# A fused cross-attention and six-layer local-attention kernel: 32-row spreading matmuls, softmax denominators shared with GpSimd, and a new order of steps on four engines

## The chip, the cores and the metric

The kernel runs on one core of one Trainium2 chip. The metric is device time of that core, in microseconds: the median of several executions.

## What is computed

A batch of 8 sequences of 256 tokens with 128 features. First comes one gated cross attention with 16 heads of 8 features, then a stack of six layers (local attention with 16 heads of 64, windows of 32 that see themselves and the window before, and a gated feed-forward block). The reference, cut to what matters here:

```
x = x + tanh(g_xattn) * xattn(layernorm(x), ctx, ctx)     # 16 heads of 8
y = layernorm(x)
for i in range(6):
    q, k, v = split(shift_tokens(y) @ Wqkv[i])            # 16 heads of 64
    q = l2norm(q) * q_scale ; k = l2norm(k) * k_scale     # norms over 64
    q, k = rotary(q), rotary(k)
    sim = 8 * q @ k2.T, masked                            # 32 queries, 64 keys
    attn = softmax(sim)                                   # max, exp, sum, divide
    y = (attn @ v2) @ Wo[i] + y
    y = ffn(shift_tokens(y)) + y                          # LN, W1, a*gelu(gate), W2
x = x + tanh(g_ffn) * y
```

## The kernel before

Every engine has its own program, written by hand, and waits on semaphores. There are two large stages.

The **cross attention** (`cross`, `cross_body`) is pipelined over the 8 sequences: body b does the projections and row maxima of sequence b (X1), the scores, exponentials and weighing of sequence b-1 (X2), and the output of b-2 (X3). On TensorE `row_scores(n)` makes scores of which VectorE takes the maxima (L673, 16 in a body, two PSUM banks in turn), `scores(s)` makes the transposed scores of two heads for ScalarE's exponentials (L478, `exps`), and `weigh(q, bank)` multiplies them with the values (bank 6) or sums them (bank 7). `weigh(q, ...)` needs the first 4q+4 exponentials, `scores(s)` the first 2s-2. VectorE's reciprocal L631 begins what it does after `weigh(3, 7)`; it comes once in each body.

The **six layers** (`pipeline`, `passes`) make 48 passes, one for each layer and sequence, and overlap three of them: part A of a pass (projection, squares, rotation, norms, values) runs beside part Bh of the pass before (scores, softmax, weighing, output projection) and part F of the one before that (feed-forward). Each engine goes through a written list of steps, and `share` picks those that a pass has. The letters are:

- TensorE (`PE_PLAN`): k project (L982, two products of 128x128 by 256 each, banks 0 and 1 in turn), g head_sums (L994), V values (L1018), R spread (L1006), S score (L1033, L1042), T turn_weights (L1055), W weigh (L1072), U turn_outputs (L1085), O project_out (L1126), F ffn (L1092 to L1116).
- ScalarE (`ACT_PLAN`): s squares (L548), n norms, v values out of PSUM (L561), x exponentials (L565), t and u evacuations (L568, L571), F feed-forward.
- VectorE (`DVE_PLAN`): c and d rotation products (L788, L791), n and N norms, H the normed heads (L799), X maxima (L804), D subtraction (L809), Z denominators (L815, L817), Y division (L823), e residual (L828), f and F feed-forward.
- GpSimd (`POOL_PLAN`): A and F shifted copies (L441, or L440 as an addition in the first two passes of a layer), m four accumulating DMAs each (L461) that add the rotated halves of four units.

fp32 products are recorded as two instructions each. `spread` turns 32 rows of norms, kept in three bf16 parts in `n_parts`, into a 128-row pattern for one pair of units. It uses all 128 rows of `rselb`, of which only one quarter of 32 rows is not zero for a unit. R0 to R7 use banks 0 and 1 in turn, and step R(n) waits for H(n-2). The 16 units are spread over the row quarters by u % 4.

Of the kernel before, what the change touches and what calls it, by code (L numbers as in the profile page):

```python
# [16 lines left out]
ALU = mybir.AluOpType  # L17
# [25 lines left out]

def shape_constants():
# [34 lines left out]
    for u in range(UNITS):  # L79
        for c in range(3):  # L80
            rsel[32 * (u % 4) + 8 * c + 2 * (u // 4) + p // D, u, p] = 256
# [19 lines left out]
def gated_flamingo(nc, x, ctx_in, xw, xvec, wn, wo, w1, w2, vec, c_rot, c_sel, c_rsel, c_onehot, out):  # L101
    with ExitStack() as st:
# [33 lines left out]
        def view(cols, *shape, dt=F32):  # L136
# [51 lines left out]
        v2 = view(4 * 2 * 512, 4, 2, 512)  # L188
        on = view(2 * 2 * 512, 2, 8, 2 * D)
# [49 lines left out]
        chain, nchain, nmid = sem("chain"), sem("nchain"), sem("nmid")  # L239
# [31 lines left out]
            S0 F1 k0 k1 S1 k2 F2 k3 T0 T1 k4 g1 W0 W1 k5 T2 k6 U0 T3 k7 W2 W3 g3 V0 V1 V2 V3 U1 O0 F4 O1 U2 U3  # L271
            R0 O2 O3 R1 F5 R2 O4 R3 O5 F6 R4 R5 O6 O7 F7 R6 R7""".split()]
        ACT_PLAN = [(x_[0], int(x_[1:])) for x_ in """
            s0 F1 s1 x0 s2 s3 t0 t1 s4 x1 s5 t2 s6 F2 t3 s7 u0 v0 F3 v1 n0 v2 u1 v3 F4 u2 u3 F5""".split()]
        DVE_PLAN = [(x_[0], int(x_[1:])) for x_ in """
            X0 X1 D0 D1 c0 d0 c1 d1 X2 X3 c2 d2 D2 c3 D3 d3 Z0 c4 d4 Y0 c5 d5 c6 f0 f1 d6 f2 c7 d7 n0 f3 Z1 Y1
            N1 N2 N3 N4 N5 N6 H0 H1 F5 H2 H3 F6 H4 e0 H5 H6 H7 F7""".split()]
        POOL_PLAN = [(x_[0], int(x_[1:])) for x_ in """
            A0 F0 m0 m1 m2 m3""".split()]
# [123 lines left out]
        def _(eng):  # L403
            eng.memset(vpad, 0.0).then_inc(zero, 1)
# [32 lines left out]
            def body(b, it, l, A, Bh, F, first):  # L437
# [5 lines left out]
                for kind, i in share(POOL_PLAN, A, Bh, F, "Am", "", "F"):  # L443
                    if kind == "A":
                        if not first:
                            eng.wait_ge(fx, it + (1 - B) + FREE)
                        eng.wait_ge(vp, it * 4 + FREE)
                        for rows, off in ((slice(0, 64), 1), (slice(64, P), 0)):
                            copy(sT[rows, :].rearrange("p (a t) -> p a t", a=1), xs[rows, seq(b, 0), off:off + T], rows).then_inc(shifted, 1)
                    if kind == "F":  # L450
                        eng.wait_ge(fmean, it - 2 + FREE)
                        eng.wait_ge(x_d, it - 1 + FREE)
                        for rows, off in ((slice(0, 64), 1), (slice(64, P), 0)):
                            copy(s2[rows, :].rearrange("p (a t) -> p a t", a=1), xs[rows, seq(b, 2), off:off + T], rows).then_inc(fsh, 1)
                    if kind == "m":
# [9 lines left out]
        def _(eng):  # L465
# [75 lines left out]
            def body(b, it, l, A, Bh, F, first):  # L541
                for kind, i in share(ACT_PLAN, A, Bh, F, "snv", "xtu", "F"):
                    if kind == "s":
                        two = slice(2 * (i % 4), 2 * (i % 4) + 2)
                        eng.wait_ge(proj, it * PAIRS + (i + 1))
                        if i >= 4:
                            eng.wait_ge(sums, it * 2 + 1)
# [55 lines left out]
        def _(eng):  # L603
# [114 lines left out]
            def body(b, it, l, A, Bh, F, first):  # L718
# [54 lines left out]
                for kind, i in share(DVE_PLAN, A, Bh, F, "cdnNH", "XDZYe", "Ff"):  # L773
                    if kind == "n":
                        eng.wait_ge(sums, it * 2 + 2)
# [36 lines left out]
                    if kind == "Z":  # L812
                        eng.wait_ge(ex_d, it * 2 + (i - 1))
                        w = pr_[:, i, :, :].rearrange("p g (r k) -> p (g r) k", r=2)
                        eng.tensor_reduce(den[:, i, :], w, AX.X, ALU.add).then_inc(den_s, 1)  # L815
# [23 lines left out]
        def _(eng):  # L839
# [4 lines left out]
            def cross_body(b, X1, X2, X3):  # L844
# [85 lines left out]
                if X3:  # L930
                    eng.wait_ge(xo_d, b - 1)
                    eng.matmul(ps[:, 7, 0:T], xw_sb[:, 3, :], xo2, start=True, stop=True).then_inc(xwo, 1)
                if X1:
# [5 lines left out]
                if X2:  # L939
                    weigh(0, 6)  # L940
                    weigh(0, 7)
                    scores(3)
                between = ((scores, 4), (weigh, 1, 6), (weigh, 1, 7), (scores, 5), (scores, 6), (weigh, 2, 6), (weigh, 2, 7), (scores, 7))
                for n, (step, *which) in enumerate(between):
                    if X1:
                        row_scores(2 * n, 2 * n + 2)
                    if X2:
                        step(*which)
# [22 lines left out]
            def body(it, A, Bh, F):  # L971
# [13 lines left out]
                def head_sums(g):  # L985
# [5 lines left out]
                    for n in range(4 * g - 4, 4 * g + 4):  # L991
                        u = ORDER[n]
                        q = u % 4
                        mm = eng.matmul(ps[32 * q:32 * q + 32, 2, 0:T], sumsel[:, u // 4, :], sq[:, n % 8, :],  # L994
# [195 lines left out]
```

## Time and profile before

| | us |
|---|---|
| median of 3 executions | 2010.08 |
| lowest and highest | 2009.19, 2016.03 |
| profiled execution, its own time | 2009.19 |
| profiled execution, span of the instructions | 2007.4 |
| cross attention and the layer norm behind it | about the first 284 |
| steady pass of the six layers | 34.60 |

The span runs from the first to the last instruction of one profiled execution. Engines are named as the profile has them: PE is TensorE (PEld its weight loads), DVE is VectorE, ACT is ScalarE, POOL is GpSimd, SP is SyncE. An L with a number is a line of the kernel. In a timeline row the first number is the start, the second the time from the start to the end of the group, and what stands in brackets is the idle time ahead of it with what ended it. Matmul ends are modelled, so the distance between two starts says more of TensorE than a duration.

### The profile page before, as it was taken

The numbers are of one execution on the slowest core, as the hardware profiler recorded it, in microseconds if no ns is written. First come the engines' busy times: TensorE is split into PE (matmuls) and PEld (weight loads), VectorE is DVE, ScalarE is ACT, GpSimd is POOL, SyncE is SP. The second block draws the span as 40 slices with busy tenths as digits, with TensorE's granted clock in tenths as the row PEclk, the third lists the DMA queues.
The fourth block names the chain that finished last, engine by engine and source line by source line (L and its number), as shares of the span: only waits on it lengthen the run. The fifth ranks groups of instructions, "written<-read, shape, count | busy, mean of one in ns | idle before, by whom it ended". The sixth has DMA issues, their size and how long they took to land.

```text
span 2007.4 us, 84438 instructions
## 1 busy us (share of the span) xinstructions
PE 1871.5 (93%) x35408; PEld 1307.7 (65%) x35408; DVE 1683.7 (84%) x3092; ACT 1040.4 (52%) x1879; POOL 721.9 (36%) x1039
## 2 busy tenths in 40 slices
PE   6888858999999999999999999999999999999996
PEld 3444425767676776767677676767677676767774
DVE  4566467989999898989989898989989899998983
ACT  2444423565645555565555556564555555555554
POOL 1000023443435344443535344343534444353530
PEclk9899978999999999999999999999999999999997
DMA  2001016564656556565646566465655556565650
GB/s 68 12 5 63 0 23 100 79 103 70 115 97 103 89 84 97 104 100 92 97 81 97 104 110 103 70 98 104 102 100 83 97 75 118 102 96 82 89 91 22
DMA packets 73332, 166.87 MB, mean 83 GB/s; under 512 B 16592, under 2 KB 23504, under 8 KB 72400
## 3 DMA queue, kind: packets, MB, share of 16 engines
q0 software_dynamic: 36864, 100.71, 38.0%
q1 hardware_dynamic: 36432, 65.68, 12.7%
q8 instruction: 23, 0.38, 0.1%
q14 instruction: 13, 0.11, 0.0%
HBM read 20.57 MB, written 1.05 MB: 11 GB/s over the span
## 4 chain that ended last, share of the span: by engine, by line
PE 45%; DVE 31%; issue 9%; ACT 2%; DVEq 0%; ACTq 0%
DVE big L791 8%; PE ps L1126 8%; PE ps L1018 7%; DVE big L788 6%; PE ps L1092 6%; PE ps L1006 4%; DVE big L809 4%; DVE top L804 4%; PE ps L1072 4%; PE ps L1116 3%; PE ps L982 3%; PE ps L1085 3%; DVE big L823 3%; DVE den L815 3%; PE ps L1042 3%
## 5 line engine op out<-in xcount | busy, mean ns | idle before, releaser
L461 POOL DMA_DIRECT2D big<-big x768 | 604.1, 1246 | 554.3 <-DVE big L791 531.0
L548 ACT ACTIVATE big<-ps 128x512 f32<-128x512 f32 x384 | 229.3, 597 | 607.7 <-PE ps L982 543.7
L982 PE MATMUL ps<-big,wn_sb 128*128 128x256 f32 x1536 | 415.2, 399 | 22.1 <-issue 14.9
L982 PEld LDWEIGHTS ps<-big,wn_sb 128*128 128x128 f32 x1536 | 274.7, 191 | 81.9 <-DVE big L791 20.6
L799 DVE TENSOR_TENSOR big<-big,ps 128x512 f32<-128x512 f32 x384 | 253.5, 681 | 65.6 <-PE ps L1006 65.3
L788 DVE TENSOR_TENSOR big<-ps,tab 128x512 f32<-128x512 f32 x384 | 259.6, 676 | 9.2 <-ACT big L548 9.2
L791 DVE TENSOR_TENSOR big<-ps,tab 128x512 f32<-128x512 f32 x384 | 261.2, 680 | 0.0
L1126 PE MATMUL ps<-big,wo_sb 128*128 128x256 f32 x768 | 213.3, 380 | 1.1 <-issue 1.1
L1018 PE MATMUL ps<-wn_sb,big 128*64 128x512 f32 x768 | 183.6, 611 | 0.3 <-issue 0.3
L441 POOL COPY big<-xs 64x256 f32 x144 | 66.2, 460 | 315.6 <-DVE xs L828 298.9
L561 ACT ACTIVATE big<-ps 128x512 f32<-128x512 f32 x192 | 112.8, 588 | 114.3 <-PE ps L1018 114.3
L1092 PE MATMUL ps<-big,w_sb 128*128 128x256 f32 (+1 forms) x576 | 155.8, 394 | 6.0 <-ACT big L583 3.6
L1072 PEld LDWEIGHTS ps<-big 64*32 64x32 f32 x12288 | 129.5, 105 | 39.6 <-issue 39.4
L1072 PE MATMUL ps<-big 64*32 64x64 f32 x12288 | 145.3, 225 | 3.9 <-issue 2.8
L1006 PE MATMUL ps<-big,rselb 128*128 128x256 bf16 x768 | 134.2, 276 | 10.3 <-DVE big L735 8.4
L1042 PEld LDWEIGHTS ps<-big 64*32 64x32 f32 x12288 | 138.7, 105 | 3.4 <-issue 0.2
L804 DVE TENSOR_REDUCE top<-ps 128x8 f32<-128x512 f32 x192 | 123.2, 683 | 20.4 <-PE ps L1042 19.5
L1042 PE MATMUL ps<-big 64*32 64x64 f32 (+1 forms) x12288 | 139.5, 222 | 0.0
L1126 PEld LDWEIGHTS ps<-big,wo_sb 128*128 128x128 f32 x768 | 127.6, 191 | 11.0 <-issue 1.3
L823 DVE TENSOR_TENSOR big<-ps,rinv 128x512 f32<-128x512 f32 x192 | 123.2, 684 | 7.0 <-PE ps L1072 2.0
L1085 PEld LDWEIGHTS ps<-sel,big 128*128 128x128 f32 x768 | 85.6, 141 | 65.8 <-issue 38.3
L809 DVE TENSOR_TENSOR big<-ps,top 128x512 f32<-128x512 f32 x192 | 126.6, 681 | 0.0
(144 smaller groups left out, 2816.5 us busy)
## 6 DMA issues: line engine op xcount, KB each, us to landing
big<-big POOLq DMA_DIRECT2D x768, 128.0 KB, 4.4
big<-big SPq DMA_DIRECT2D x96, 256.0 KB, 4.1
big<-big SPq DMA_DIRECT2D x96, 192.0 KB, 4.3
wn_sb<-in_wn SPq DMA_DIRECT2D x6, 1024.0 KB, 7.3
wn_sb<-in_wn SPq DMA_DIRECT2D x6, 512.0 KB, 5.4
wo_sb<-in_wo SPq DMA_DIRECT2D x6, 512.0 KB
w_sb<-in_w SPq DMA_DIRECT2D x6, 341.0 KB, 3.0
w_sb<-in_w SPq DMA_DIRECT2D x6, 192.0 KB, 3.3
```

What stands on the lines that cost most here:

```text
L461: eng.dma_start(rot[to:to + 32, at:at + 4, :], src[32 * r:32 * r + 32], accum_op=ALU.add).then_inc(added[i], 16)
L548: eng.activation(sq[:, two, :], ps[:, i % 2, :].rearrange("p (a t) -> p a t", a=2), ACT.Square).then_inc(sq_d, 1)
L788: eng.tensor_tensor(rot[:, ORDER[2 * i]:ORDER[2 * i] + 2, :], bank, tab[:, 2 * k:2 * k + 1, :].to_broadcast((P, 2, T)), ALU.mult)
L791: eng.tensor_tensor(qs[:, 2 * i:2 * i + 2, :], bank, tab[:, 2 * k + 1:2 * k + 2, :].to_broadcast((P, 2, T)), ALU.mult).then_inc(rot_d, 1)
L799: eng.tensor_tensor(hat[:, two, :], rot[:, two, :], ps[:, i % 2, :].rearrange("p (a t) -> p a t", a=2), ALU.mult).then_inc(hat_d, 1)
L982: mm = eng.matmul(ps[:, k % 2, a * T:a * T + T], wn_sb[:, u * P:u * P + P], sT, start=True, stop=True)
L1006: mm = eng.matmul(ps[:, n % 2, a * T:a * T + T], rselb[:, 2 * HATS[n] + a, :], n_parts, start=True, stop=True)
L1018: mm = eng.matmul(ps[64 * r:64 * r + 64, j % 2, :], sT[:, 64 * j:64 * j + 64], wv[:, :, r, :], start=True, stop=True, skip_group_check=True)
L1042: mm = eng.matmul(ps[WIN * w:WIN * w + WIN, 5 + r, KW * g + skip:KW * g + KW], hat[rows, p, at:at + WIN], hat[rows, PAIRS + p, at - WIN + ...
L1072: mm = eng.matmul(ps[WIN * w:WIN * w + WIN, 5 + r, D * g:D * g + D], pts[rows, q, P * a + WIN * w:P * a + WIN * w + WIN], v2[rows, win // ...
L1092: return eng.matmul(ps[0:m, 3, at:at + T], w1_sb[:, o:o + m], xn, start=True, stop=True)
L1126: mm = eng.matmul(ps[:, 2, T:2 * T], wo_sb[:, p, :], osb[:, p, :], start=p == 0, stop=p == PAIRS - 1)
```

## The change

Four things change at once. The spreading matmuls use 32 rows: units are assigned to row quarters (`QUAD`, `SLOT`) such that a group of four matmuls, for two pairs of units at a time, alternates between two quarters; a group waits for both banks. Head sums are written in the new places. The softmax denominators are halved twice by additions on GpSimd (`dn2`, `dn4`), and VectorE reduces a quarter of the elements. The lists of steps are reordered on all four engines, with Y1 behind the norms and U1 ahead of the values. In the cross attention TensorE takes weigh(0, 6) ahead of `normed_tokens`, weigh(1, ...) ahead of the first row scores, and the last eight row scores in two groups of four.

```
+QUAD = [u // 2 % 2 + 2 * (u // PAIRS) for u in range(UNITS)]
+SLOT = [u % 2 + 2 * (u // 4 % 2) for u in range(UNITS)]
...
         for c in range(3):
-            rsel[32 * (u % 4) + 8 * c + 2 * (u // 4) + p // D, u, p] = 256
+            rsel[32 * QUAD[u] + 8 * c + 2 * SLOT[u] + p // D, u, p] = 256
     parts = -np.stack([(m // 8 >= 1) & (m < 24), m // 8 == 2], 1).astype(f)
...
         v2 = view(4 * 2 * 512, 4, 2, 512)
+        dn2, dn4 = view(512 * 2, 2, 16, 32), view(256 * 2, 2, 16, 16)
         on = view(2 * 2 * 512, 2, 8, 2 * D)
...
                              "wo_d", "x_d", "w_go", "s_go", "vf_free", "y2_d", "den_h", "den_s"))
-        chain, nchain, nmid = sem("chain"), sem("nchain"), sem("nmid")
+        chain, nchain, nmid, r_go = sem("chain"), sem("nchain"), sem("nmid"), sem("r_go")
 
...
         PE_PLAN = [(x_[0], int(x_[1:])) for x_ in """
-            S0 F1 k0 k1 S1 k2 F2 k3 T0 T1 k4 g1 W0 W1 k5 T2 k6 U0 T3 k7 W2 W3 g3 V0 V1 V2 V3 U1 O0 F4 O1 U2 U3
-            R0 O2 O3 R1 F5 R2 O4 R3 O5 F6 R4 R5 O6 O7 F7 R6 R7""".split()]
+            S0 k0 k1 F1 S1 k2 k3 T0 T1 F2 k4 k5 g1 W0 W1 T2 k6 T3 k7 U0 U1 g3 W2 W3 V0 V1 V2 V3 F4 R0 O0 U2 U3
+            O1 R2 F5 O2 O3 R4 O4 O5 F6 O6 R6 O7 F7""".split()]
         ACT_PLAN = [(x_[0], int(x_[1:])) for x_ in """
-            s0 F1 s1 x0 s2 s3 t0 t1 s4 x1 s5 t2 s6 F2 t3 s7 u0 v0 F3 v1 n0 v2 u1 v3 F4 u2 u3 F5""".split()]
+            s0 s1 x0 F1 s2 s3 F2 t0 t1 x1 s4 s5 s6 t2 t3 s7 u0 n0 v0 v1 F3 v2 u1 v3 F4 u2 u3 F5""".split()]
         DVE_PLAN = [(x_[0], int(x_[1:])) for x_ in """
-            X0 X1 D0 D1 c0 d0 c1 d1 X2 X3 c2 d2 D2 c3 D3 d3 Z0 c4 d4 Y0 c5 d5 c6 f0 f1 d6 f2 c7 d7 n0 f3 Z1 Y1
-            N1 N2 N3 N4 N5 N6 H0 H1 F5 H2 H3 F6 H4 e0 H5 H6 H7 F7""".split()]
+            X0 X1 D0 D1 c0 c1 d0 d1 X2 X3 c2 d2 c3 d3 D2 D3 f0 Z0 f1 c4 d4 c5 d5 Y0 f2 c6 d6 f3 n0 c7 d7 Z1 N1
+            N2 N3 N4 N5 N6 Y1 H0 H1 H2 H3 F5 H4 H5 F6 H6 e0 H7 F7""".split()]
         POOL_PLAN = [(x_[0], int(x_[1:])) for x_ in """
-            A0 F0 m0 m1 m2 m3""".split()]
+            A0 F0 Z0 m0 Z1 m1 m2 m3""".split()]
 
...
         def _(eng):
+            eng.sem_inc(den_d, FREE)
             eng.memset(vpad, 0.0).then_inc(zero, 1)
...
 
-                for kind, i in share(POOL_PLAN, A, Bh, F, "Am", "", "F"):
+                for kind, i in share(POOL_PLAN, A, Bh, F, "Am", "Z", "F"):
                     if kind == "A":
...
                         eng.wait_ge(vp, it * 4 + FREE)
+                        if Bh:
+                            eng.wait_ge(den_d, it * 2 - 2 + FREE)
                         for rows, off in ((slice(0, 64), 1), (slice(64, P), 0)):
...
                         eng.wait_ge(x_d, it - 1 + FREE)
+                        if not A:
+                            eng.wait_ge(den_d, it * 2 - 2 + FREE)
                         for rows, off in ((slice(0, 64), 1), (slice(64, P), 0)):
                             copy(s2[rows, :].rearrange("p (a t) -> p a t", a=1), xs[rows, seq(b, 2), off:off + T], rows).then_inc(fsh, 1)
+                    if kind == "Z":
+                        eng.wait_ge(ex_d, it * 2 + (i - 1))
+                        if A:
+                            eng.wait_ge(shifted, it * 2 + 2)
+                        if F:
+                            eng.wait_ge(fsh, it * 2 - 2)
+                        w = pr_[:, i, :, :].rearrange("p g (r k) -> p (g r) k", r=2)
+                        eng.tensor_tensor(dn2[:, i, :, :], w[:, :, 0:WIN], w[:, :, WIN:KW], ALU.add).then_inc(den_h, 1)
+                        eng.wait_ge(den_h, it * 2 + (i - 1))
+                        eng.tensor_tensor(dn4[:, i, :, :], dn2[:, i, :, 0:WIN // 2], dn2[:, i, :, WIN // 2:WIN], ALU.add).then_inc(den_d, 1)
                     if kind == "m":
...
                         if i >= 4:
-                            eng.wait_ge(sums, it * 2 + 1)
+                            eng.wait_ge(sums, it * 4 + 2)
                         eng.activation(sq[:, two, :], ps[:, i % 2, :].rearrange("p (a t) -> p a t", a=2), ACT.Square).then_inc(sq_d, 1)
...
                     if kind == "n":
-                        eng.wait_ge(sums, it * 2 + 2)
+                        eng.wait_ge(sums, it * 4 + 4)
                         eng.tensor_scalar(n_s, ps[:, 2, 0:T], 1e-24, 65536.0, ALU.max, ALU.mult).then_inc(ss_d, 1)
...
                     if kind == "Z":
-                        eng.wait_ge(ex_d, it * 2 + (i - 1))
-                        w = pr_[:, i, :, :].rearrange("p g (r k) -> p (g r) k", r=2)
-                        eng.tensor_reduce(den[:, i, :], w, AX.X, ALU.add).then_inc(den_s, 1)
+                        eng.wait_ge(den_d, it * 2 + (i - 1 + FREE))
+                        eng.tensor_reduce(den[:, i, :], dn4[:, i, :, :], AX.X, ALU.add).then_inc(den_s, 1)
                         eng.wait_ge(den_s, it * 2 + (i - 1))
...
                     eng.matmul(ps[:, 7, 0:T], xw_sb[:, 3, :], xo2, start=True, stop=True).then_inc(xwo, 1)
+                if X2:
+                    weigh(0, 6)
                 if X1:
...
                 if X2:
-                    weigh(0, 6)
                     weigh(0, 7)
                     scores(3)
-                between = ((scores, 4), (weigh, 1, 6), (weigh, 1, 7), (scores, 5), (scores, 6), (weigh, 2, 6), (weigh, 2, 7), (scores, 7))
-                for n, (step, *which) in enumerate(between):
+                    weigh(1, 6)
+                    weigh(1, 7)
+                for n, s in ((0, None), (2, 4), (4, 5), (6, "w"), (8, 6), (12, 7)):
+                    if X2 and s == "w":
+                        weigh(2, 6)
+                        weigh(2, 7)
+                    elif X2 and s:
+                        scores(s)
                     if X1:
-                        row_scores(2 * n, 2 * n + 2)
-                    if X2:
-                        step(*which)
+                        row_scores(n, n + (4 if n in (8, 12) else 2))
                 if X2:
...
                         eng.wait_ge(x_d, it - 1 + FREE)
-                    for n in range(4 * g - 4, 4 * g + 4):
-                        u = ORDER[n]
-                        q = u % 4
-                        mm = eng.matmul(ps[32 * q:32 * q + 32, 2, 0:T], sumsel[:, u // 4, :], sq[:, n % 8, :],
-                                        start=n < 4, stop=n >= 12, skip_group_check=True)
-                    mm.then_inc(sums, 1)
+                    for a in range(2):
+                        for n in range(4 * g - 4 + a, 4 * g + 4, 2):
+                            u = ORDER[n]
+                            q = QUAD[u]
+                            mm = eng.matmul(ps[32 * q:32 * q + 32, 2, 0:T], sumsel[:, SLOT[u], :], sq[:, n % 8, :],
+                                            start=g == 1 and a == 0, stop=g == 3 and a == 1, skip_group_check=True)
+                        mm.then_inc(sums, 1)
 
...
                         eng.wait_ge(r_d, it + 1)
-                    if n < 2:
-                        eng.wait_ge(vev, it * 4 + (3 + n))
+                        eng.wait_ge(vev, it * 4 + 4)
                     else:
-                        eng.wait_ge(hat_d, it * PAIRS + (n - 1))
+                        eng.wait_ge(hat_d, it * PAIRS + n)
+                    eng.sem_inc(r_go, 1)
                     for a in range(2):
-                        mm = eng.matmul(ps[:, n % 2, a * T:a * T + T], rselb[:, 2 * HATS[n] + a, :], n_parts, start=True, stop=True)
-                    mm.then_inc(rb, 1)
+                        for m in (n, n + 1):
+                            u = 2 * HATS[m] + a
+                            q = QUAD[u]
+                            mm = eng.matmul(ps[:, m % 2, a * T:a * T + T], rselb[32 * q:32 * q + 32, u, :], n_parts[32 * q:32 * q + 32, :],
+                                            start=True, stop=True, skip_group_check=True)
+                            if a == 1:
+                                mm.then_inc(rb, 1)
 
```

## Rows read from the trace of the kernel before

**Rows 1.** The page, busy time of each engine over the span.
```profile
PE 1871.5 (93%) x35408; PEld 1307.7 (65%) x35408; DVE 1683.7 (84%) x3092; ACT 1040.4 (52%) x1879; POOL 721.9 (36%) x1039
```

**Rows 2.** Windows: stretch, its length, each engine's busy time, TensorE's clock, DMA.
```profile
61.28:91.61 30.33, 26.42 (x259) 14.63 (x259) 18.28 (x42) 12.47 (x28) 1.25 (x8) 0.89 0.04 11
...
121.88:149.13 27.25, 23.43 (x259) 13.26 (x260) 18.19 (x43) 12.47 (x28) 1.25 (x8) 1.00 0.03 10
...
sum 173.84, PE 150.56 PEld 83.36 DVE 108.17 ACT 74.87 POOL 7.53; mean PE 25.09 PEld 13.89 DVE 18.03 ACT 12.48 POOL 1.25
...
1045.70:1080.30 34.60, 33.93 (x696) 24.63 (x695) 31.16 (x58) 19.28 (x34) 14.39 (x20) 1.00 0.55 87
1115.50:1151.80 36.30, 34.09 (x696) 24.57 (x695) 33.22 (x63) 19.40 (x34) 15.28 (x20) 1.00 0.46 59
```

**Rows 3.** Timeline of TensorE, one steady pass of the layers.
```profile
1047.45 0.41 PE L1033 MATMUL ps<-mask_cb,id 64*32 64x512 bf16 x8 [0.19 <-issue]
...
1051.78 0.41 PE L1033 MATMUL ps<-mask_cb,id 64*32 64x512 bf16 x8 [0.31 <-DVE big L809]
...
1067.34 3.83 PE L1018 MATMUL ps<-wn_sb,big 128*64 128x512 f32 x16
1071.10 0.66 PE L1085 MATMUL ps<-sel,big 128*128 128x128 f32 x4
...
1074.19 0.38 PE L1006 MATMUL ps<-big,rselb 128*128 128x256 bf16 x2
1074.41 1.03 PE L1126 MATMUL ps<-big,wo_sb 128*128 128x256 f32 x4
1075.28 0.38 PE L1006 MATMUL ps<-big,rselb 128*128 128x256 bf16 x2
...
1082.09 0.41 PE L1033 MATMUL ps<-mask_cb,id 64*32 64x512 bf16 x8 [0.24 <-issue]
```

**Rows 4.** Timeline of VectorE in the same pass: D0 D1, Z0, X0 X1.
```profile
1050.36 1.28 DVE L809 TENSOR_TENSOR big<-ps,top 128x512 f32<-128x512 f32 x2
...
1058.76 1.21 DVE L815 TENSOR_REDUCE den<-big 128x16 f32<-128x1024 f32 x1
...
1083.79 1.29 DVE L804 TENSOR_REDUCE top<-ps 128x8 f32<-128x512 f32 x2 [0.43 <-PE ps L1042]
```

**Rows 5.** Timeline of TensorE, one pass of the cross attention.
```profile
127.70 0.41 PE L904 MATMUL ps<-mrow,onehot 32*128 32x512 bf16 x2
128.04 0.70 PE L861 MATMUL ps<-big,xw_sb 128*128 128x256 f32 x2
128.57 0.60 PE L862 MATMUL ps<-big,xw_sb 128*128 128x256 f32 x2
...
134.60 1.07 PE L920 MATMUL ps<-big 128*32 128x256 f32 x16
135.60 0.39 PE L881 MATMUL ps<-big 32*128 32x256 bf16 x4
135.93 1.07 PE L920 MATMUL ps<-big,sel 128*32 128x256 f32 x16
```

**Rows 6.** Groups by line and form, from 1000 to 1400 us.
```profile
L461 POOL DMA_DIRECT2D big<-big x179 | 141.0, 1236 | 129.2 <-DVE big L791 118.1 <-issue 11.1
...
L548 ACT ACTIVATE big<-ps 128x512 f32<-128x512 f32 x89 | 53.2, 597 | 141.5 <-PE ps L982 127.1 <-PE ps L994 14.3
...
L565 ACT ACTIVATE big<-big 128x1024 f32<-128x1024 f32 x22 | 23.1, 1050 | 0.5 <-DVE big L809 0.5
...
L440 POOL TENSOR_TENSOR big<-xs,zeros 64x256 f32<-64x256 f32 x12 | 8.9, 742 | 26.6 <-DVE xs L828 25.4 <-PE ps L1018 0.7
```

**Rows 7.** The page, DMA issues: size and median time to landing.
```profile
big<-big POOLq DMA_DIRECT2D x768, 128.0 KB, 4.4
```

**Rows 8.** Timelines of ScalarE and VectorE, the same pass as in rows 5.
```profile
132.78 1.09 ACT L478 ACTIVATE big<-ps 128x512 f32<-128x512 f32 x2 [2.25 <-PE ps L904]
...
132.86 2.54 DVE L673 TENSOR_REDUCE mcol<-ps 128x2 f32<-128x512 f32 x4 [1.40 <-PE ps L881]
```

## The prediction

> **What bounds the kernel now.** I read the busy times first, then the windows by stage, then the timelines of one steady pass, then of one pass of the cross attention. The page says that TensorE is busy for 93% of the span [rows 1]. The windows split this: a steady pass of the six-layer part lasts 34.60 us, with TensorE busy 33.93, VectorE 31.16, GpSimd 14.39 and the clock at 1.00, its upper level of 2.4 GHz [rows 2]. So 46 of the 48 passes are TensorE's, and what can be won there is TensorE work plus the gaps between its steps. Six passes of the cross attention sum to 173.84 us [rows 2]: two take 27.2 at clock 1.00, four take 29.2 to 30.3 at 0.89 to 0.91.
>
> In the timelines the reader is to see where TensorE waits. I cut the pass at four starts: S0 1047.45, S1 1051.78, V0 1067.34 and the next S0 1082.09 [rows 3]. The parts are 4.33, 15.56 and 14.75 us. From D1's end (1051.64, [rows 4]) to `n` VectorE works without a hole and TensorE waits for it at S1 (0.31 us [rows 3]), k4, U0 and k7. From V0 on TensorE is in the lead and VectorE waits.
>
> **R, the spreading of the norms.** Before: 8 steps of two full-height bf16 matmuls; one costs 0.22 us, the distance from 1074.19 to 1074.41 [rows 3]; 8 cost 1.73. After: four groups of four 32-row matmuls, in which two row quarters alternate. Do two quarters run side by side? Yes: the cross attention's row scores are such a group, four 32-row bf16 matmuls of 256 columns on two quarters, and the next step starts 0.33 us later (135.60 to 135.93 [rows 5]), where one after another they would need 0.43. But TensorE changes its tile form into and out of the group. In the same rows the steps around it take 1.00 us (134.60 to 135.60) for 0.87 of columns (16 x 54 ns: 16 records, four beside each other), so 0.13 of it is the change. From a 32-row bf16 step into full fp32 weights: the two L904 matmuls, side by side 0.21, take 0.34 (127.70 to 128.04), and the first fp32 step behind them 0.53 for 0.43 (128.04 to 128.57) [rows 5]. A group of R thus costs 0.33 + 0.11 ahead + 0.08 behind = 0.52 against 2 x 0.22 = 0.43. Its bounds are 0.22 (change free) and 0.61 (all four losses at their highest). Four groups: +0.35 us a pass, from -0.87 to +0.70. The halved columns are paid away in form changes, of which there are eight more.
>
> Those rows show that each change of form costs about 0.1 us. The Trainium skill, "TensorEngine Tiling (Array Packing)", section "Tiling Modes", says that a change of tiling mode, not of tile, drains TensorE; the trace agrees, with 0.13 us lost per change. The same skill's "TensorE: Matmul & The Clock Gate", Part 3, has matmuls on different row groups run at once; by that alone R would fall from 1.73 to 0.87 us.
>
> **The denominators.** VectorE's two reductions of 1024 elements (1.21 us [rows 4]) become reductions of 256, estimated at 0.4 (one of 512 takes 0.69, as in X0, one of 1024 1.21 [rows 4], so each 512 cost 0.52 and about 0.15 is fixed), so VectorE loses 1.6 us a pass. GpSimd gets an addition of 512 and one of 256 elements: its 256-element addition takes 0.74 us [rows 6], so at most 2.2 per Z; as fast as VectorE it would be 1.1. Z0 runs right after x0 and is done long before VectorE wants it. Z1 stands ahead of m1 to m3, whose issues occupy GpSimd for 141.0 us in 179, 3.15 us for the four of one m [rows 6]. x1 ends 8.45 us after D1's end, so Z1 ends by 10.8 and m1 by 14.0; H1 wants m1's data at 22. m3 waits for d7 (16.6) as before, is issued by 20.3, lands some 4.4 us later [rows 7], and H5 comes at 26.4: 1.7 us of cover; if Z took 2 us longer nothing would change, as m3 still waits for d7. Price: nothing on the path.
>
> **The new order, D1's end to V0** (t = 0 at D1's end; VectorE 0.60 us a step, ScalarE 0.60 for an evacuation, 1.05 for an exponential [rows 6]). c0 c1 d0 d1 end at 0.6, 1.2, 1.8, 2.4, so k2 waits for d0 until 1.84 (+0.11); k2 k3 T0 T1 F2 end at 4.98; k4 goes, k5 waits for d3 until 6.18 (+0.33), g1 and W0 W1 end at 9.60. VectorE has D3 done at 7.33, Z0 and the f steps at 8.7, then waits for s4, which stands behind x1 on ScalarE (9.05). So d4 ends at 10.36 and k6 waits 0.36 behind T2; d5 ends at 11.56, Y0 at 12.77, U0 waits for it (+0.22) until 12.82. U0 U1 to 13.8, g3 to 14.8, W2 W3 to 16.24. V0 starts 16.10 us after S1 instead of 15.56: 0.49 of this is U1, which moved here. The 0.8 us that VectorE saves at Z0 end in its wait for s4. Queued behind these waits are T3, k7 and g3, all of them counted.
>
> **V0 to S0.** V 3.76 (1067.34 to 1071.10), four R groups 2.08, eight O 3.44 (two take 0.87, 1074.41 to 1075.28 [rows 3]), U2 U3 as long as two O 0.87, F4 with its form change 0.97, F5 0.87, F6 0.92, F7 (three products and a change) 1.35: 14.26, against 14.75 with U1. N6 ends 19.9 and Y1 21.15, before H0 at 21.5. R0 now waits for all four evacuations (20.95, it starts at 21.0). Each later R waits for both banks, but H1 ends at 22.8, H3 at 24.9 and H5 at 27.1, where R2, R4 and R6 come at 23.2, 25.3 and 27.9: no wait. VectorE idles about 0.8 before H2, which is covered by TensorE's own work. S0 to S1 stays at 4.33, as F1, k0 and k1 only change places.
>
> Sum: 16.10 + 14.26 + 4.33 = 34.69 against 34.60, +0.1 a pass, some +4 us over 46. The layer's start (36.30 us instead of 34.60 [rows 2]) puts five small operations on VectorE before X0, where it now idles 1.2 instead of 0.43 us [rows 4]: -3 in five layers. With R at its bounds the pass is 33.5 or 35.0.
>
> **The cross attention.** t = 0 at the reciprocal, full clock (121.88 and 149.13 are two of them [rows 2]). The end of a pass hangs on: chain to projections, 16 maxima of 0.65 us on VectorE (10.4), their transpose, the last weighing. Before: the row scores are issued right behind scores(3), and VectorE starts at 132.86 [rows 8], t = 10.98. After: weigh(0,6) goes ahead of the transposes, which keeps scores(3) where it was, but weigh(1,6) and weigh(1,7) now stand before the first row scores, and they need the exponentials of scores(3), which start at 132.78 and take 1.09 [rows 8]. So weigh(1) runs 12.05 to 14.0 and the maxima start at 14.35: 3.4 us later, while VectorE stands idle. Then weigh(2) needs the exponentials of scores(5) (18.2), and rows 6 and 7 stand behind it: maxima 6, 7 start at 20.5, 2.2 us after maximum 5. Rows 8 to 15 run at VectorE's pace behind scores(6) and scores(7); the last maximum ends at 27.4 (before: 23.1). The tail is shorter, because scores(7) and its exponentials are done by then: transpose 0.55, weigh(3,7) 1.0, so 28.86 instead of 4.17 us behind. Net 28.86 against 27.25, +1.6. Six passes: 173.2 if none falls to the lower clock, 183 with the same share of slow ones as now, 191 if all (3.0 us each [rows 2]); against 173.84. The seventh pass adds 1.6, the drain of the stage about 1. So +2 to +20; I take +12.
>
> Total, on the profiled execution (span 2007.4, its time 2009.2, 0.9 below the median): 2009.2 + 12 + 4 - 3 = 2022.
>
> **Rivals.**
> 1. *R's form changes are hidden in part.* For it: TensorE is the bound, so each saved column counts. Against it: [rows 5]. With a group at 0.33, nothing lost ahead of it or behind, the pass is 34.69 - 4 x 0.19 = 33.9, and the time 2009.2 + 12 - 3 - 46 x 0.7 = 1986; with 0.22 it is 33.5 and 1967. This is the faster side: it decides once a group costs under 0.39 us. The rule of the Trainium skill, "TensorE: Matmul & The Clock Gate", Part 3, taken alone, gives this rival.
> 2. *The reordered cross attention keeps the clock up.* The clock is down in four of six passes now, 0.89 to 0.91 in the mean, and the new order spreads the waits differently, with TensorE at work nearer to the pass's end. All passes at 28.86: six give 173.2, no loss. With the steady part at +0.1 the time is 2011, no change.
> 3. *Both costs at the high end*: R at 0.61 and all cross passes slow, 2009.2 + 20 + 20 = 2049. For it: nearly every step I left unwaited has under 0.3 us of cover, and s4, s7 and k6 now lie in a row behind each other.
>
> **Chances.** Forecast (2016 to 2036) 0.42, rival 3 and what lies near it 0.10, rival 2 0.25, rival 1 0.23. A measurement of this kernel tells about 0.5%, 10 us, from no change. Slower by over that: most of the forecast and rival 3, 0.49. Same: rival 2 and the forecast's low end, 0.27. Faster 0.24. The likeliest case's own range is 2016 to 2036; with rival 2, part of rival 1 and most of rival 3 the range is 1980 to 2050.
>
> **What would show it.** R groups of about 0.5 us from start to next step (0.3 refutes me); steady passes of 34.4 to 34.9; denominators of 0.4 us on VectorE with no wait for GpSimd; in the cross attention a wait of 4 to 5 us before the first maximum, one of 2 us before maximum 6, and distances of 28.9 us or more between reciprocals. Wrong I would be if the steady pass fell below 34 us, or if weigh(1) did not hold back the row scores.

## The result, and the profile after

The changed kernel is slower: 2062.66 us (median of four executions, 2059.90 to 2075.56) against 2012.64 for the kernel before (the median of the four executions beside it), a ratio of 1.0262 with a 95% interval of 1.0213 to 1.0309. I had forecast 2022 and at most 2050. The profiled execution took 2055.98 us with a span of 2054.2.

The windows of the changed kernel, six passes of the cross attention, then one steady pass and the first full pass of the layers (stretch, length, busy time of PE, PEld, DVE, ACT, POOL, clock, DMA), answer to [rows 2]:

```profile
66.39:97.02 30.63, 25.04 (x259) 13.71 (x259) 18.18 (x43) 12.59 (x28) 1.27 (x8) 0.94 0.04 10
97.02:129.51 32.49, 26.98 (x259) 14.46 (x259) 18.21 (x43) 12.60 (x28) 1.27 (x8) 0.86 0.03 8
129.51:161.46 31.95, 26.44 (x259) 14.09 (x260) 18.13 (x43) 12.65 (x28) 1.26 (x8) 0.88 0.03 8
161.46:193.82 32.36, 26.85 (x259) 14.23 (x259) 18.12 (x42) 12.59 (x28) 1.26 (x8) 0.86 0.03 8
193.82:228.41 34.59, 29.01 (x259) 15.39 (x260) 18.21 (x42) 12.65 (x28) 1.26 (x8) 0.80 0.23 84
228.41:262.66 34.25, 28.74 (x260) 15.16 (x260) 17.05 (x33) 12.65 (x28) 1.27 (x8) 0.80 0.00 0
1017.80:1052.30 34.50, 34.12 (x696) 23.41 (x695) 29.45 (x56) 19.39 (x34) 18.14 (x24) 1.00 0.57 87
382.20:423.80 41.60, 35.56 (x690) 23.66 (x685) 29.16 (x56) 19.59 (x34) 18.10 (x24) 0.96 0.48 75
```

Three things are to be seen. The six passes sum to 196.3 us against 173.84, and none runs at clock 1.00. The steady pass is 34.5 us, as before. The first full pass takes 41.6. The last reciprocal of the cross attention comes at 286.0 instead of 254.9 (+31.1). From one residual step e0 to the next, five of the 48 passes (the first full one, and four at 38.4, 38.1, 37.6 and 37.6) hold 19 us over what the same places take elsewhere in this run. The other passes give some 3 us back. That is the 47 us of the two spans.

VectorE in one pass of the cross attention, against [rows 8]: the reciprocal, then the first maxima.

```profile
129.51 1.76 DVE L652 RECIPROCAL big<-ps 128x256 f32<-128x256 f32 x1 [2.42 <-PE ps L940]
...
144.19 2.54 DVE L694 TENSOR_REDUCE mcol<-ps 128x2 f32<-128x512 f32 x4 [3.89 <-PE ps L901]
147.21 1.29 DVE L694 TENSOR_REDUCE mcol<-ps 128x2 f32<-128x512 f32 x2 [0.47 <-PE ps L901]
150.56 3.79 DVE L694 TENSOR_REDUCE mcol<-ps 128x2 f32<-128x512 f32 x6 [2.06 <-PE ps L901]
```

The first maximum starts 14.68 us after the reciprocal (10.98 before), and maximum 6 waits 2.06 us: both gaps stand where the prediction put them. The 3.89 us ahead of the first one lie just under the 4 to 5 that it gave as a sign. TensorE's list in the same pass shows what it waits for, and what follows: weigh(1) 1.17 us idle for ScalarE, rows in fours that wait for VectorE, and then weighings of 1.9 us where [rows 5] have 1.07, at the lower of the two clock levels, 1.2 GHz.

```profile
141.90 1.07 PE L940 MATMUL ps<-big 128*32 128x256 f32 x16 [1.17 <-ACT big L499]
...
148.27 1.07 PE L940 MATMUL ps<-big 128*32 128x256 f32 x16 [1.01 <-ACT big L499]
...
156.00 1.18 PE L901 MATMUL ps<-big 32*128 32x256 bf16 x4 [0.92 <-DVE mcol L694]
157.11 1.93 PE L940 MATMUL ps<-big 128*32 128x256 f32 x16
```

TensorE in the steady pass, against [rows 3]: S0, S1, V0, two of the R groups with what follows them, S0.

```profile
1018.84 0.41 PE L1065 MATMUL ps<-mask_cb,id 64*32 64x512 bf16 x8
...
1023.17 0.41 PE L1065 MATMUL ps<-mask_cb,id 64*32 64x512 bf16 x8 [0.19 <-DVE big L830]
...
1039.24 3.71 PE L1050 MATMUL ps<-wn_sb,big 128*64 128x512 f32 x16
...
1048.44 0.39 PE L1036 MATMUL ps<-big,rselb 32*128 32x256 bf16 x4
1048.77 1.13 PE L1158 MATMUL ps<-big,wo_sb 128*128 128x256 f32 x4
1049.73 1.03 PE L1124 MATMUL ps<-big,w_sb 128*128 128x256 f32 x4
1050.60 0.59 PE L1158 MATMUL ps<-big,wo_sb 128*128 128x256 f32 x2
1051.12 0.39 PE L1036 MATMUL ps<-big,rselb 32*128 32x256 bf16 x4
1051.44 0.70 PE L1158 MATMUL ps<-big,wo_sb 128*128 128x256 f32 x2
...
1053.37 0.41 PE L1065 MATMUL ps<-mask_cb,id 64*32 64x512 bf16 x8
```

The parts are 4.33, 16.07 and 14.13 us (predicted 4.33, 16.10 and 14.26). A group takes 0.33 us to the next start, the O pair behind it 0.96 instead of 0.87 (1048.77 to 1049.73), the single O ahead of it 0.52 instead of 0.43 (1050.60 to 1051.12): 0.51 us, as priced (0.52).

One of the long passes, GpSimd, VectorE and TensorE:

```profile
1355.99 3.15 POOL L482 DMA_DIRECT2D big<-big  x4 [3.05 <-issue]
...
1366.88 0.69 DVE L820 TENSOR_TENSOR big<-big,ps 128x512 f32<-128x512 f32 x1 [4.28 <-DMA big<-big]
1367.71 0.39 PE L1036 MATMUL ps<-big,rselb 32*128 32x256 bf16 x4 [3.48 <-DVE big L820]
```

H5 waits 4.28 us for the last accumulating DMAs, whose issue had paused for 3.05 us, and TensorE waits behind it. In the waits of the whole kernel, VectorE now waits ten times for such a DMA, 21.1 us; the kernel before never did:

```profile
DVE big L820 <- DMA big<-big: 21.1, 10, 4.6
```

### The profile page after: what moved, and what is told of

Its sections match the earlier page's. It is cut to its first block, busy times and chain, and to the rows that moved or that the text cites. A ratio compares the mean times of both kernels' runs of the same rounds, so it can differ in the third digit from the quotient of the medians.

```text
span 2054.2 us, 84918 instructions
## 1 busy us (share of the span) xinstructions
PE 1901.6 (93%) x35408; PEld 1262.4 (61%) x35408; DVE 1590.3 (77%) x3092; ACT 1046.8 (51%) x1879; POOL 901.4 (44%) x1231
## 4 chain that ended last, share of the span: by engine, by line
PE 69%; DVE 13%; issue 9%; ACT 4%; DMA 3%; POOL 2%; DVEq 0%; SPq 0%; ACTq 0%; POOLq 0%
PE ps L1007 10%; PE ps L1158 8%; PE ps L1050 7%; PE ps L1124 6%; PE ps L1104 6%; DVE big L809 4%; PE ps L1020 4%; PE ps L1117 4%; PE ps L940 4%; DVE big L812 3%; PE ps L1074 3%; PE ps L1148 3%; DMA big<-big 3%; PE ps L1036 3%; PE ps L920 2%
## 5 line engine op out<-in xcount | busy, mean ns | idle before, releaser
L1007 PE MATMUL ps<-big,wn_sb 128*128 128x256 f32 x1536 | 407.8, 399 | 27.4 <-issue 15.0
L473 POOL TENSOR_TENSOR big<-big 128x512 f32<-128x512 f32 x96 | 123.6, 1287 | 347.8 <-ACT big L586 347.8
L1158 PE MATMUL ps<-big,wo_sb 128*128 128x256 f32 x768 | 226.1, 397 | 0.0
L1124 PEld LDWEIGHTS ps<-big,w_sb 128*128 128x128 f32 (+1 forms) x576 | 96.0, 180 | 68.8 <-issue 51.5
L694 DVE TENSOR_REDUCE mcol<-ps 128x2 f32<-128x512 f32 x128 | 82.0, 687 | 60.7 <-PE ps L901 60.4
```

What stands on the lines that cost most here:

```text
L473: eng.tensor_tensor(dn2[:, i, :, :], w[:, :, 0:WIN], w[:, :, WIN:KW], ALU.add).then_inc(den_h, 1)
L1007: mm = eng.matmul(ps[:, k % 2, a * T:a * T + T], wn_sb[:, u * P:u * P + P], sT, start=True, stop=True)
L1124: return eng.matmul(ps[0:m, 3, at:at + T], w1_sb[:, o:o + m], xn, start=True, stop=True)
L1158: mm = eng.matmul(ps[:, 2, T:2 * T], wo_sb[:, p, :], osb[:, p, :], start=p == 0, stop=p == PAIRS - 1)
```

## The experiments

All were timed in rounds beside the kernel before, whose median on those chips was 2010 to 2012 us. Ratios are to it, with 95% intervals.

**The cross attention alone: cross_only.** The kernel before with the new `cross_body`.

```
                 if X2:
+                    weigh(0, 6)
...
-                    weigh(0, 6)
                     weigh(0, 7)
                     scores(3)
+                    weigh(1, 6)
+                    weigh(1, 7)
...
+                for n, s in ((0, None), (2, 4), (4, 5), (6, "w"), (8, 6), (12, 7)):
```

> The kernel before with the new order of the cross attention alone. Theory A (two thirds of the loss are made there: the first maxima wait for weigh(1), and the thinner work lets TensorE fall to its lower clock in every pass): 2041 us, +28 to +33, the reciprocals 31 to 35 us apart. Theory B (the cross attention costs what I had predicted, +12, and the rest comes from a start of the six layers that is shifted): 2022 us.

2044.6 us, 1.0168 (1.0151 to 1.0185): +33. Theory A holds in time and place: six passes of 31.9 to 34.6 us at clocks of 0.80 to 0.88. How much of this is the clock and how much the waits, w1_late and cross_warm below are to show.

**The rest alone: main_only.** The changed kernel with `cross_body` from before.

> The changed kernel with the order of the cross attention from before: 32-row groups, denominators on GpSimd and the four new lists stay. Theory A: steady passes of 34.53 us, but single passes 3 us longer where the accumulating DMAs land late: 2022 to 2028 us. Theory B (the steady part is at least as good as before once the cross attention is left alone): 2005 to 2012 us.

2037.7 us, 1.0134 (1.0117 to 1.0151): +26, more than theory A gave. Steady passes are 34.5, nine passes lie between 35.9 and 39.9 us, and VectorE waits ten times for a DMA, 22.0 us in all.

The lists of the cross attention are those of before here, and yet its last reciprocal comes 4.8 us later (259.7 instead of 254.9), because all six passes are slow and not four. Two of them:

```profile
150.77:180.72 29.95, 26.04 (x259) 14.27 (x260) 18.29 (x43) 12.47 (x28) 1.26 (x8) 0.90 0.03 9
210.25:239.92 29.67, 25.66 (x260) 14.30 (x262) 17.02 (x34) 12.53 (x28) 1.26 (x8) 0.91 0.00 0
```

With this same order, the profiled executions have four slow passes (before), five (z1_later, z_only, z_rows32, z_groups) or six (main_only, full_rows, den_dve), and the last reciprocal lies between 254.9 and 260.8. Within the kernel before, TensorE's longest waits are alike in a pass of 27.2 us and in one of 30.3 (1.48 us in both). So up to 6 us between two runs can be the clock of the cross attention and nothing of the edit.

**GpSimd's order: z1_later.**

```
-            A0 F0 Z0 m0 Z1 m1 m2 m3
+            A0 F0 Z0 m0 m1 Z1 m2 m3
```

> As main_only, with GpSimd's list A0 F0 Z0 m0 m1 Z1 m2 m3, so that the second set of accumulating DMAs no longer stands behind the second denominator. Theory C (the late passes come from m1 and m2 being held back by Z1, so that m1 to m3 go out back to back and land late): no wait of H for a DMA, 8 to 16 us under main_only, 2005 to 2015 us. Theory D (they come from the 3 us pauses in GpSimd's own issuing ahead of m3, which the new order merely has no cover for): the same number of long passes, within 4 us of main_only.

2018.68 us, 1.0040 (1.0026 to 1.0054): 19 us under main_only, more than theory C gave, and 17 of it between the first and the last e0. Most long passes are gone, which is theory C. Not all: VectorE still waits three times for a DMA, 5.8 us, 4.2 of it in one pass of 37.9 us, where GpSimd's issuing had paused for 4.67 us. For that pass theory D holds. The other pauses are still there (2.7 to 3.0 us) and cost little now. GpSimd in a steady pass, first of the changed kernel, whose order main_only has, then of z1_later:

```profile
1033.57 6.34 POOL L482 DMA_DIRECT2D big<-big  x8
1040.13 3.15 POOL L482 DMA_DIRECT2D big<-big  x4 [0.23 <-issue]
```

```profile
1032.04 3.14 POOL L482 DMA_DIRECT2D big<-big  x4 [0.19 <-issue]
1034.06 2.41 POOL L473 TENSOR_TENSOR big<-big 128x512 f32<-128x512 f32 x1
...
1042.44 3.14 POOL L482 DMA_DIRECT2D big<-big  x4 [1.86 <-DVE big L812]
```

With Z1 ahead of m1, m1, m2 and m3 go out back to back; with it behind m1 they are spread, and m3 finds GpSimd free and waits only for its data.

**The height of the spreading matmuls: full_rows.** z1_later with full rows:

```
-    rselb[32 * q:32 * q + 32, u, :], n_parts[32 * q:32 * q + 32, :]
+    rselb[:, u, :], n_parts
```

> As z1_later, but each spreading matmul again reads all 128 rows; groups of four, places in the list and waits stay. Theory C1 (form changes cost what halved columns win): groups take 0.43 us without loss around them, the steady pass stays within 0.15 us of 34.53 and the time within 7 us of z1_later. Theory C2 (the 32-row form is a gain): 0.2 to 0.4 us a pass more, 10 to 20 us slower than z1_later.

2007.52 us, 0.9984 (0.9971 to 0.9997): 11 us faster than z1_later. Neither theory had this sign. The steady pass falls from 34.53 to 34.33: four groups of 0.43 (by distances of starts, as in the prediction) are cheaper than four of 0.51. By the groups it should be 0.32 a pass and it is 0.20. Between the first and the last e0 of the two profiles it is 9 us.

**Parts of the new cross attention: w06_early, w1_late.** The first moves only `weigh(0, 6)`; the second is cross_only with

```
                     scores(3)
-                    weigh(1, 6)
-                    weigh(1, 7)
...
                         row_scores(n, n + (4 if n in (8, 12) else 2))
+                    if X2 and n == 2:
+                        weigh(1, 6)
+                        weigh(1, 7)
```

> The kernel before with one step of the cross attention moved: weigh(0, 6) ahead of the normed tokens. My account says it takes 1.07 us ahead of the projections and gives 1.0 back behind them: within 4 us of the kernel before, 2008 to 2016 us. Rival: it delays the projections and with them the whole pass by 1 us and makes room for the lower clock: 2018 us or more.

> As cross_only, but weigh(1, 6) and weigh(1, 7) come behind row scores 2 and 3. Theory A1 (the loss of 33 us hangs on the row scores that stand behind weigh(1) and its exponentials): the first maximum starts near 11 us after the reciprocal, 10 to 20 us of the 33 come back, 2025 to 2035 us. Theory A2 (it hangs on the maxima in groups of four at the end): under 5 us come back, over 2039 us.

w06_early: 1999.08 us, 0.9948 (0.9931 to 0.9966), 11 us faster, which neither side expected. w1_late: 2023.61 us, 1.0065 (1.0049 to 1.0082), so 21 of the 33 us come back, and the first maximum starts at 11.3 us after the reciprocal (theory A1). A wait of 2.52 us behind the first four maxima and the lower clock (0.89 to 0.90) stay. Passes 2 and 4 in the windows of w06_early, then two of w1_late:

```profile
91.18:118.31 27.13, 23.80 (x259) 13.34 (x259) 18.19 (x43) 12.48 (x28) 1.27 (x8) 1.00 0.04 10
...
145.45:172.59 27.14, 23.79 (x259) 13.35 (x259) 18.18 (x42) 12.49 (x28) 1.27 (x8) 1.00 0.04 10
```

```profile
94.26:124.23 29.97, 25.61 (x259) 13.59 (x259) 18.10 (x43) 12.47 (x28) 1.26 (x8) 0.89 0.03 9
124.23:154.46 30.23, 25.87 (x259) 13.84 (x260) 18.10 (x42) 12.47 (x28) 1.26 (x8) 0.90 0.03 9
```

A pass of w06_early is 27.1 us at clock 1.00, as long as the fast passes of the kernel before (27.25): the step costs what it gives, and what is gained is the clock, at 1.00 in five of six passes where the kernel before had two. 9 of the 11 us are there at the first e0. The five runs that have the order of before with this step alone have one or two slow passes in six, against four to six without it: in each of them the clock is kept up better, in none fully.

**The clock by itself: cross_warm, full_rows_warm.** Matmuls whose results nobody reads, put where TensorE waits (bank free, 512 bf16 columns each; 18 a pass in cross_only, nine a pass in full_rows). They add work and leave every output as it is.

```
+                def warm(bank, need, count):
+                    eng.wait_ge(cast, 4)
+                    if need:
+                        eng.wait_ge(xex, b * H + (need - H))
+                    for _ in range(count):
+                        eng.matmul(ps[:, bank, :], rselb[:, 0, :], rselb[:, 0:4, :].rearrange("p a b -> p (a b)"), ...)
```

> As cross_only, with 18 matmuls a pass that compute nothing used, of 128x128 by 512 bf16, in the waits of the cross attention's TensorE list. If the lower clock makes half of the loss, granted clock 1.00 and passes of 28.9 to 29.5 us: 2022 to 2030 us. If the loss is all waiting, the passes stay above 32 us and the time at 2044 or more.

> As full_rows, with nine such unused matmuls a pass in the two waits of the cross attention of the kernel before (ahead of the normed tokens and of weigh(3, 6)). If the clock there costs 3 us in each slow pass: all passes 27.3 to 27.6 us, 12 to 20 us under full_rows, about 1992 us, and 1% faster than the kernel before. If not, the added matmuls cost 0 to 5 us.

cross_warm: 2025.14 us, 1.0074 (1.0057 to 1.0091). full_rows_warm: 1993.54 us, 0.9919 (0.9901 to 0.9937). One pass of cross_warm and its first maxima:

```profile
123.05:152.93 29.88, 27.78 (x277) 14.50 (x277) 18.29 (x42) 12.58 (x28) 1.25 (x8) 1.00 0.03 9
```

```profile
152.93 1.76 DVE L631 RECIPROCAL big<-ps 128x256 f32<-128x256 f32 x1 [0.44 <-PE ps L920]
...
167.16 2.54 DVE L673 TENSOR_REDUCE mcol<-ps 128x2 f32<-128x512 f32 x4 [3.89 <-PE ps L881]
```

With more work each pass falls from between 31.9 and 34.6 us to 29.9, all at 1.00, and the wait ahead of the first maximum stays (3.89 us). So at least 19 us of cross_only's time hang on the lower clock (2044.6 to 2025.1), and by the last reciprocal 24 (290.2 to 265.8), of which the first full pass of the layers takes 3 back. These 19 are not a share of the 33, as the kernel before loses to the lower clock too. In full_rows_warm all six passes take 27.2 us, and the time is 14 us under full_rows:

```profile
114.70:141.87 27.17, 25.31 (x268) 13.98 (x268) 18.18 (x42) 12.47 (x28) 1.25 (x8) 1.00 0.03 10
```

With the clock at full in both orders, the new one is 2.7 us a pass longer. That is an upper bound for its waits, as the unused matmuls can cost time themselves. The changed kernel's own passes, 30.63 us at 0.94 and 34.59 at 0.80, drawn on in a line to 1.00, give an estimate of 28.9, 1.7 us over the 27.25 of the kernel before.

**The offload alone: z_only.** The kernel before with Z0 and Z1 on GpSimd at the places of the change, and all other lists from before.

> The kernel before with only the denominators' additions moved to GpSimd, at the places of the change (Z0 ahead of m0, Z1 ahead of m1), all other lists as before. Theory E (the offload hurts only together with the new VectorE list, which takes the cover of the last DMAs away: H5 came 5 us after they landed): within 6 us of the kernel before, no wait of H for a DMA. Theory F (Z1 ahead of m1 hurts in any order): single passes 2 to 4 us longer, 2018 us or more.

1991.52 us, 0.9905 (0.9888 to 0.9921): 19 us faster, which neither theory had. Nor was the cover whole, as theory E had it: two waits for a DMA are left, in passes of 38.5 and 36.4 us, so a part of theory F is true.

```profile
DVE big L815 <- DMA big<-big: 5.0, 2, 2.6
```

Steady passes take 34.0 us. From S1 to V0 it is now 14.92 instead of 15.56 us, first z_only, then the kernel before:

```profile
1046.13:1061.05 14.92, 14.92 (x471) 11.75 (x471) 14.71 (x27) 9.01 (x16) 10.20 (x12) 1.00 0.48 59
```

```profile
1051.78:1067.34 15.56, 15.39 (x470) 11.82 (x470) 15.46 (x27) 9.02 (x16) 6.44 (x9) 1.00 0.53 67
```

VectorE was busy for 15.46 of 15.56 us there: in the old list it set this stretch, and what Z0 no longer costs (0.8 us) comes back nearly in full.

**The offload taken back: den_dve.** full_rows with VectorE's reduction of 1024 elements.

> As full_rows (cross attention and full-height spreading from before, new lists), with the denominators reduced by VectorE alone, 1.21 us each. If VectorE's 1.6 us a pass are covered, as TensorE is the bound, passes stay at 34.3 to 34.4 us and the one pass of 38 us that waited for a DMA goes: 2000 to 2008 us. If the offload is worth something, passes of 34.6 us or more: 2012 us and up.

2023.75 us, 1.0053 (1.0035 to 1.0072), 2010.77 to 2026.39: 16 us slower than full_rows, passes of 34.57 instead of 34.33, which is 11 us of it. The offload has a value in the new lists too, where I had given it none. The ten executions spread over 16 us, those of full_rows over 11; why stays open.

**Form and grouping in the old lists: z_rows32, z_groups.** z_only with the four groups of 32 rows, and with four groups of full rows. Both also write the head sums in the new places, as the groups need them there.

```
-            R0 O2 O3 R1 F5 R2 O4 R3 O5 F6 R4 R5 O6 O7 F7 R6 R7
+            R0 O2 O3 F5 R2 O4 O5 F6 R4 O6 O7 F7 R6
```

> z_only with the spreading in four groups of 32-row matmuls, in the list from before (R0 O2 O3 F5 R2 O4 O5 F6 R4 O6 O7 F7 R6). In the new lists a group costs 0.32 us and about 0.1 on each side. Theory G (those 0.5 us against 0.43 are all): 0.2 to 0.4 us a pass over z_only, 2000 to 2010 us. Theory H (in the old list, where R and H are in step, waiting for both banks costs more): 0.6 us a pass or more, over 2015 us.

> z_rows32 with full-height matmuls in the groups: what is left over z_only is the price of grouping (each group waits for both banks). Theory G: under 0.1 us a pass, 1990 to 1996 us. Theory H: most of the loss of z_rows32 stays.

2023.75 us, 1.0059 (1.0042 to 1.0076), and 2023.64 us, 1.0068 (1.0052 to 1.0085). Theory H: the form changes nothing here, but the grouping costs 0.54 us a pass, 32 us in all with a first full pass of 40 us instead of 34. V0 to S0, first z_groups, then z_only, and the group R4 of z_groups:

```profile
1045.06:1060.31 15.25, 14.90 (x82) 9.48 (x79) 11.03 (x24) 9.13 (x16) 7.17 (x11) 1.00 0.83 140
```

```profile
1061.05:1075.76 14.71, 14.52 (x83) 9.48 (x80) 11.18 (x24) 9.13 (x16) 7.92 (x12) 1.00 0.84 145
```

```profile
1056.76 0.60 PE L1030 MATMUL ps<-big,rselb 128*128 128x256 bf16 x4 [0.15 <-DVE big L819]
```

A group here waits for VectorE to have read both banks, and z_rows32 has the same wait at the same place. The head sums are not what costs: S1 to V0 is 14.94 us, in z_only 14.92.

**What wins, together: best_a, best_b, z_w06, z_later_w06.** `weigh(0, 6)` early in full_rows, in den_dve, in z_only, and in z_only with Z1 behind m1.

> full_rows with weigh(0, 6) ahead of the normed tokens, the one step of the new cross attention that gained. If the two gains add, 2007.5 - 11 = 1996 us, 0.7% under the kernel before; if the clock falls back in the cross attention, 2004 us or more.

> den_dve with the same step moved: 11 us under den_dve, about 1993 us if the cover holds, the fastest of all without added matmuls.

> The two parts of the change that won alone, together: additions on GpSimd, weigh(0, 6) early; all else as before. If they add: 1991.5 - 11 = 1981 us, 1.5% under the kernel before. If not: 1990 us.

> z_w06 with Z1 behind m1 on GpSimd. If the single long passes of z_only (38.5 us) come from m1 behind Z1, 4 us under z_w06; if Z1 is now late for Y1 or the pauses in GpSimd's issuing are the cause, the same within 2 us or slower.

best_a 1999.79 us, 0.9940 (0.9915 to 0.9965); best_b 2010.61 us, 0.9999 (0.9987 to 1.0011), 17 us over what was expected, as den_dve had come out slower than its own forecast; z_w06 1981.97 us, 0.9851 (0.9834 to 0.9867); z_later_w06 1974.59 us, 0.9816 (0.9800 to 0.9833). Each time the step gains 8 to 13 us. With Z1 behind m1 it is another 7, but only 2 of these lie between the first and the last e0, where the two long passes are gone; the rest is spread over the cross attention (0.9), the start of the layers (1.8) and the end of the kernel (1.3), and nothing shows that the edit made it. The last one beats both kernels, by 36 us the one before.

## Why the prediction was wrong

The direction was right, the size a quarter of the measured one, and the range did not hold it.

- **The cross attention, predicted +12, measured +31 to +33.** This is the step that failed most. Its waits were placed right and sized nearly right (14.35 predicted for the first maximum, 14.68 found; 2.2 for the second gap, 2.06 found; a pass of 28.86 at full clock, where the estimate from the rows is 28.9 and cross_warm, with its unused matmuls, gives 29.9). What was mis-sized is the term for the clock: I took 3.0 us for a slow pass and four slow ones in six, which is 10 us. With the new waits all six are slow and the worst spend 34.6 us at 0.80. The six passes sum to 196.3 us, 23 over six of 28.9, and over the 191 that I gave for all of them slow. TensorE is idle for 5.5 us in such a pass, before for 3.8 to 3.9. The two ends were too small as well: 1.6 predicted for a seventh pass, 5.1 found ahead of the first reciprocal; about 1 for the drain, 3.6 found between the last two. Rival 2, a clock kept up by the new order, was the opposite of what came; weigh(0, 6) alone does keep it up in most passes.
- **"Price: nothing on the path" for GpSimd's part**, wrong in both directions. The offload is worth 19 us (z_only), because in the old order Z0 lay on VectorE's chain through c4 and k6; I had only followed it in the new one, where it ends in a wait for s4. And Z1 ahead of m1 costs 19 us in the new lists (main_only to z1_later), in the old ones at most 7. I had the 1.7 us of cover that H5 keeps, and called them enough: m3 was issued at the time predicted in the steady pass, but landings take 5.1 us in the median instead of 4.4, and where GpSimd's issuing pauses for 3 us nothing hides it.
- **R**, predicted 0.52 us a group, found 0.51. The 32-row form loses to full rows (11 us in the new order, nothing in the old one): a group takes 0.33 and loses 0.09 on either side, and rival 1 fell on it. The Trainium skill says in "TensorE: Matmul & The Clock Gate", Part 3, that matmuls on different row groups overlap; this trace agrees, with 0.33 us for four. The Trainium skill says in "TensorEngine Tiling (Array Packing)", "Tiling Modes", that a change of tiling mode drains TensorE; the 0.09 us on either side agree with that.
- **The steady pass**, predicted 34.69, found 34.53. Right as a sum, and it hid an offset: in the old lists the offload gives 0.64 us and the grouping takes 0.54.
- **The first full pass**, 41.6 us, was in no step. TensorE stops there inside single groups of matmuls, and the profile shows no releaser:

```profile
385.12 0.34 PE L1074 MATMUL ps<-big 64*32 64x64 f32 x13 [1.48 <-issue]
...
391.49 0.54 PE L1074 MATMUL ps<-big 64*32 64x64 f32 x35 [2.01 <-issue]
```

The runs with the old spreading steps have a first full pass of 33.7 to 34.6 us, but cross_warm, which has them too, has 37.7. In those with grouped steps it is 5 to 7 us over the steady one, in full_rows_warm 1.7. A single stop of this kind (2.82 us, at 328.77) is in the kernel before too. It comes once in an execution; why is open.

Changed one at a time, the parts in the layers are, in medians: offload -19 (z_only), grouping +32 (z_groups), 32-row form 0 (z_rows32), and the new lists with Z1 ahead of m1 +14 (z_rows32 to main_only). Such a chain ends at main_only, +26, whatever its parts are, so that they add up proves nothing. The steady pass of z_rows32 is 34.50 us and that of main_only 34.55: the new lists win nothing there. They win some 1.5 us at each start of a layer and lose the cover of the DMAs: VectorE waits for them 22.0 us in main_only and 2.4 us in z_rows32, though Z1 is ahead of m1 in both. With Z1 behind m1 (z1_later) the new lists are 5 us under z_rows32.

The 26 of main_only and the 33 of cross_only make 60, where both together show 50. The profiles have most of the difference. In main_only 4.8 us are a lower clock in the cross attention of before; with the new one, what the clock costs is in cross_only's 33 already. The last reciprocal of cross_only comes at 290.2, with three of the six passes at 0.80 where the changed kernel has two. And the 47 passes from S0 to S0 sum to 2.7 us less in the changed kernel than in main_only.

## What to carry to other kernels

Where the granted clock is already below full in some passes of a stage, price a new wait twice: once as a wait, once as what the clock takes afterwards, and take for the second every pass slow, and slower than the slowest so far. Count the slow passes of each run before a few microseconds are put down to an edit. Splitting a matmul over row quarters did not pay here, between steps of another form: the two changes of form cost more than the overlap won. When work is moved onto a queue that also issues transfers, ask not whether the work is late but whether the transfers behind it are still spread out and still have cover for a pause.

## What was not expected of the hardware

- Nine or 18 unused matmuls a pass made the kernel 14 and 19 us faster, as the clock of the six passes went to 1.00 (from 0.89 to 0.91, and from 0.80 to 0.88).
- Passes of one program with the same work and nearly the same waits of TensorE took 27.2 us at clock 1.00 and 30.3 at 0.89.
- GpSimd's issuing of the accumulating DMAs pauses for 2.7 to 4.7 us, some 250 to 270 us apart or twice that (608.9, 857.9, 1356.0, 1626.8 and 1876.7 us in the changed kernel, 1067.2 and 1315.4 in the kernel before), with no releaser in the profile.
- GpSimd's addition of 512 fp32 elements took 1.29 us in the mean (1.25 to 2.07, longer where it overlaps the end of a DMA issue), that of 256 elements 0.73, and VectorE's operations beside them kept their durations (0.68).
